# A two-layer graph attention kernel: a side value behind each head's 96 columns, an earlier first table, and projections of 480 and 288 columns

**Trace summary.** One profiled execution on the slowest core, in us unless ns is written; L12 is line 12 of the kernel. 1 busy time (PEld: TensorE's weight loads), 2 busy tenths in 40 slices (PEclk: granted clock), 3 DMA queues, 4 the chain that ended last, 5 costly groups with the idle time before them and its releaser, 6 DMA issues.

```text
span 1152.5 us, 14595 instructions
## 1 busy us (share of the span) xinstructions
PE 958.4 (83%) x4110; PEld 633.0 (55%) x4110; DVE 989.4 (86%) x1487; ACT 525.8 (46%) x1646; POOL 657.7 (57%) x542
## 2 busy tenths in 40 slices
PE   5999288899888898888899999667777777778995
PEld 3655266566555566555588755333444444444885
DVE  6675599999999999999897664399999999998965
ACT  2000267777776777777681310034444444444012
POOL 1176578888888888888300002157777777772000
PEclk9899599999999999999999999879999999999998
DMA  8322657777776777766400514258888888884201
GB/s 283 111 58 63 216 153 197 202 197 195 197 200 181 198 198 197 195 197 199 148 6 1 177 57 166 78 187 280 280 280 280 267 289 277 281 276 132 88 28 40
DMA packets 46670, 203.15 MB, mean 176 GB/s; under 512 B 9192, under 2 KB 9818, under 8 KB 46378
## 3 DMA queue, kind: packets, MB, share of 16 engines
q0 software_dynamic: 35776, 170.96, 49.4%
q1 hardware_dynamic: 10856, 31.73, 7.7%
HBM read 190.43 MB, written 12.23 MB: 176 GB/s over the span
## 4 chain that ended last, share of the span: by engine, by line
DVE 30%; PE 28%; issue 19%; POOL 18%; DMA 2%; ACT 2%; DVEq 1%; SPq 0%; ACTq 0%; POOLq 0%
POOL gring L528 15%; DVE z L1006 13%; PE ps L1272 13%; PE ps L1405 10%; DVE z L1054 7%; POOL fring L533 3%; PE ps L1372 2%; DVE lgt L1024 1%; DVE lgt L1028 1%; DMA gring<-fs_table,srcq 1%; PE ps L1408 1%; DMA fring<-fd_table,dstrow 1%; DVE gmax L1031 1%; DVE stats L742 1%; DVE z L1059 0%
## 5 line engine op out<-in xcount | busy, mean ns | idle before, releaser
L528 POOL DMA_INDIRECT gring<-fs_table,srcq x344 | 439.6, 1278 | 253.2 <-DMA fs_table<-vres 135.9
L1372 PE MATMUL ps<-gring,lnwb 128*128 128x388 f32 x688 | 237.8, 499 | 87.7 <-ACT lnwb L620 87.7
L1372 PE MATMUL ps<-gring,ident 128*128 128x388 f32 x688 | 256.1, 507 | 52.5 <-POOL gring L556 36.7
L612 ACT ACTIVATE gring<-gring 128x96 f32<-128x96 f32 x1024 | 276.7, 360 | 1.4
L1372 PEld LDWEIGHTS ps<-gring,lnwb 128*128 128x128 f32 x688 | 128.1, 191 | 195.7 <-ACT lnwb L620 85.4
L1372 PEld LDWEIGHTS ps<-gring,ident 128*128 128x128 f32 x688 | 121.9, 192 | 163.1 <-POOL gring L556 61.5
L1006 DVE TENSOR_TENSOR z<-gring,fring 128x1552 f32<-128x1552 f32 x86 | 153.4, 1784 | 17.1 <-DMA fring<-fd_table,dstrow 11.8
L1059 DVE SCALAR_TENSOR_TENSOR z<-z,a 128x770 f32<-128x770 f32 x172 | 158.5, 959 | 1.5
L1006 DVE TENSOR_TENSOR z<-gring,ps 128x1540 f32<-128x1540 f32 x86 | 150.8, 1754 | 9.8 <-ACT ps L628 9.6
L1054 DVE SCALAR_TENSOR_TENSOR z<-z,a 128x1536 f32<-128x1536 f32 x86 | 152.3, 1771 | 2.9
L1405 PE MATMUL ps<-vres,gring 128*128 x564 | 144.5, 396 | 3.0 <-POOLq L583 1.0
(11 more groups left out here) (261 smaller groups left out, 863.8 us busy)
## 6 DMA issues: line engine op xcount, KB each, us to landing
gring<-fs_table,srcq POOLq DMA_INDIRECT x344, 4.7
fs_table<-vres SPq DMA_DIRECT2D x10, 388.0 KB, 2.7
fd_table<-vres SPq DMA_DIRECT2D x10, 388.0 KB, 2.5
gring<-in_L_gnn_W1s_dram SPq DMA_DIRECT2D x1, 2304.0 KB, 10.4
vres<-in_L_gnn_W1d_dram SPq DMA_DIRECT2D x1, 2304.0 KB, 18.3
gring<-in_L_gnn_Wos_dram SPq DMA_DIRECT2D x1, 2304.0 KB, 8.4
vres<-in_L_gnn_Wod_dram SPq DMA_DIRECT2D x1, 2304.0 KB, 11.8
h_saved<-vres SPq DMA_DIRECT2D x1, 1920.0 KB, 8.8
```

What stands on the lines that cost most here:

```text
L528: po.indirect_dma_start(gring[:, u, j, :], None, fs_table[l], bass.IndirectOffsetOnAxis(ap=srcq[:, t, j:j + 1], axis=0))\
L612: last = nc.scalar.activation(part, part, ACT.Copy, scale=gring[:, u, j, D + h:D + h + 1])
L1372: last = mm(ps[:, 2 * u + hf, 0:HALF], by, gring[:, u, j, hf * HALF:(hf + 1) * HALF], start=(at == 0), stop=(at == G - 1), skip_group_chec ...
```

**Old kernel.**

| what | before |
|---|---|
| profiled execution: its own time / its span | 1154.31 us / 1152.5 us |
| mean granted TensorE clock | 0.969 |
| busy over the span: PE / DVE / ACT / POOL | 958.4 / 989.4 / 525.8 / 657.7 us |
| 130 to 560 us (most of the first layer's edge loop), busy: PE / DVE / ACT / POOL | 375.87 / 412.63 / 312.17 / 354.98 us |
| 690 to 740 us (second layer's tables), busy: PE / DVE | 48.30 / 23.70 us |
| 740 to 1060 us (most of the second layer's edge loop), busy: PE / DVE | 234.03 / 306.60 us |

**Reference program.**

```python
def gatv2(x, src, dst, Ws, bs, Wd, bd, attn):
    H, D = attn.shape
    fs = (x @ Ws + bs).reshape(-1, H, D)
    fd = (x @ Wd + bd).reshape(-1, H, D)
    e = leaky_relu(fs[src] + fd[dst], 0.2)
    logits = einsum('ehd,hd->eh', e, attn)
    m = segment_max(logits, dst, num_segments=N)
    ex = exp(logits - m[dst])
    denom = segment_sum(ex, dst, num_segments=N)
    alpha = ex / denom[dst]
    return elu(segment_sum(alpha[:, :, None] * fs[src], dst, num_segments=N))

h0 = maximum(layernorm(x), 0)
h = gatv2(h0, src, dst, W1s, b1s, W1d, b1d, attn1).reshape(N, 768)    # 8 heads
h = layer_norm(h + h0, ln1_w, ln1_b)
out = gatv2(h, src, dst, Wos, bos, Wod, bod, attno).reshape(N, 768)   # 1 head
return x + layer_norm(out, lno_w, lno_b)
```

**Patch.**

- First layer's rows are laid out as 8 times 97 columns: the 96 of a head, then its side value. The reduction of edges 2 and 3 runs over 97 columns and writes the logits, and L1028 is gone. In the fold, the first slice takes the last 17 columns of each head, and the small matmul is gone. The save of a sum takes three ScalarE instructions, which put the data and the side values apart again.
- The projection of a table is cut at column 480 instead of 384. The last table of each layer is stored in two parts, the first when its first 480 columns are done.
- In the second layer the first table is made after the last chunk's mean, before its ELU and its normalisation. The constants of the second layer are made after the one-hot matrices. The memset of the side columns of all four table buffers is gone, and the side value is 0.25 times a product with 0.8 times the attention vector.

```diff
-        redu = sb("redu", [P, 2, H1])
+    HD = D // H1
+    CUT = HD * -(-5 * H1 // 8)
+    SPANS = ((0, CUT), (CUT, D))
@@ SyncE, stores of the tables
+                    cut = 0
+                    if n == 2 * NC - 1:
+                        cut = CUT if l else CUT // HD * (HD + 1)
+                        sp.wait_ge(half_ready, l + 1)
+                        sp.dma_start(to[c * P:(c + 1) * P, 0:cut], tbl[:, n % 4, 0:cut]).then_inc(tbl_stored[n % 4], 16)
                     sp.wait_ge(tbl_ready, 2 * NC * l + n + 1)
-                    sp.dma_start(to[c * P:(c + 1) * P, :], tbl[:, n % 4, :]).then_inc(tbl_stored[n % 4], 16)
+                    sp.dma_start(to[c * P:(c + 1) * P, cut:ROW], tbl[:, n % 4, cut:ROW]).then_inc(tbl_stored[n % 4], 16)
@@ ScalarE, save (first layer)
-                nc.scalar.activation(row[:, 0:HALF], ps[:, b, 0:HALF], ACT.Copy)
-                nc.scalar.activation(row[:, HALF:ROW], ps[:, b + 1, 0:HALF], ACT.Copy).then_inc(sum_saved[l], 1)
+                for k in range(2):
+                    nc.scalar.activation(row[:, k * (D // 2):(k + 1) * (D // 2)].rearrange("p (h d) -> p h d", d=HD),
+                                         data_of(ps[:, b + k, 0:HALF]), ACT.Copy)
+                nc.scalar.activation(row[:, D:ROW].rearrange("p (k h) -> p k h", k=2),
+                                     ps[:, b:b + 2, 0:HALF].rearrange("p k (h d) -> p k h d", d=HD + 1)[:, :, :, HD],
+                                     ACT.Copy).then_inc(sum_saved[l], 1)
@@ VectorE, table
-                for hf in range(2):
-                    at = slice(hf * wide, (hf + 1) * wide)
+                for hf, (a, z1) in enumerate(SPANS):
...
                     ve.wait_ge(proj_mm, 2 * (2 * NC * l + n) + hf + 1)
-                    tt(tbl[:, k, at], ps[:, b + hf, 0:wide], bias[:, m, at], ALU.add).then_inc(proj_read, 1)
+                    tt(to, shaped(ps[:, b + hf, 0:wide]), shaped(bias[:, m, a:z1]), ALU.add).then_inc(proj_read, 1)
                     ve.wait_ge(proj_read, 2 * (2 * NC * l + n) + hf + 1)
-                    step(tt(tmp[:, at], tbl[:, k, at], a02[:, at], ALU.mult))
+                    step(tt(shaped(tmp[:, a:z1]), to, shaped(by[:, a:z1]), ALU.mult))
+                    last = nc.vector.reduce_sum(side, shaped(tmp[:, a:z1]), axis=AX.X)
+                    if hf == 0 and n == 2 * NC - 1:
+                        last.then_inc(half_ready, 1)
@@ VectorE, logits (first layer)
-                    r23 = mark(nc.vector.tensor_reduce(redu[:, :, :],
-                                                       z[:, 2:4, 0:D].rearrange("p j (h d) -> p j h d", h=H),
+                    r23 = mark(nc.vector.tensor_reduce(lgt[:, 2:4, :],
+                                                       z[:, 2:4, :].rearrange("p j (h d) -> p j h d", h=H),
                                                        axis=AX.X, op=ALU.add))
                     ve.wait_ge(folded, t + 1)
                     nc.vector.tensor_reduce(lgt[:, 0:2, :],
-                                            ps[:, 6, 0:2 * D // FOLD].rearrange("p (j h n) -> p j h n", j=2, h=H),
+                                            ps[:, 6, 0:2 * H * FW].rearrange("p (j h n) -> p j h n", j=2, h=H),
                                             axis=AX.X, op=ALU.add).then_inc(fold_read, 1)
+                    ve.wait_ge(fold_read, t + 1)
                     need(r23)
-                    g23 = mark(tt(lgt[:, 2:4, :], redu[:, :, :], z[:, 2:4, D:ROW], ALU.add))
-                    ve.wait_ge(fold_read, t + 1)
-                    need(g23)
@@ VectorE, relu_weigh
-                two = z[:, 2 * half:2 * half + 2, 0:D]
-                return nc.vector.scalar_tensor_tensor(two, two, 0.0, bc(a08[:, 0:D], 1, 2), ALU.max, ALU.mult)
+                two = z[:, 2 * half:2 * half + 2, :].rearrange("p j (h d) -> p j h d", h=H1)[:, :, :, 0:HD]
+                by = bc(a08[:, 0:D].rearrange("p (h d) -> p h d", h=H1), 1, 2)
+                return nc.vector.scalar_tensor_tensor(two, two, 0.0, by, ALU.max, ALU.mult)
@@ VectorE, end of make_hots, and nodes between the means and the rows of a group
+                if l == 0:
+                    table_consts(1)
...
+                    if g == 2 and l == 0:
+                        table(1, 0)
                     for c in group:
...
-                if l == 0:
-                    table_consts(1)
...
-                for n in range((3, 0)[l], 2 * NC):
+                for n in range((3, 1)[l], 2 * NC):
@@ TensorE, project
-                for hf in range(2):
+                for hf, (a, z1) in enumerate(SPANS):
                     for k in range(KC):
-                        last = mm(ps[:, b + hf, 0:D // 2], hT[:, k, c * P:(c + 1) * P],
-                                  (ws, wd[l])[m][:, k, hf * (D // 2):(hf + 1) * (D // 2)],
+                        last = mm(ps[:, b + hf, 0:z1 - a], hT[:, k, c * P:(c + 1) * P], (ws, wd[l])[m][:, k, a:z1],
                                   start=(k == 0), stop=(k == KC - 1))
@@ TensorE, fold
-                    mm(to, ident[:, :], parts[:, 0, :, :], start=True, stop=False, skip_group_check=True)
-                    mm(to[:, :, 0], ident[:, :], z[:, j, D:ROW], start=False, stop=False, skip_group_check=True)
-                    for f in range(1, FOLD):
-                        last = mm(to, ident[:, :], parts[:, f, :, :], start=False, stop=(f == FOLD - 1),
-                                  skip_group_check=True)
+                    mm(to, ident[:, :], rows[:, :, HD + 1 - FW:HD + 1], start=True, stop=False, skip_group_check=True)
+                    for f in range(FOLD - 1):
+                        last = mm(to[:, :, 0:FW - 1], ident[:, :], rows[:, :, f * (FW - 1):(f + 1) * (FW - 1)],
+                                  start=False, stop=(f == FOLD - 2), skip_group_check=True)
```

More of the change, by code:

```diff
@@ L35, in gnn_kernel @@
     HALF = ROW // 2
+    HD = D // H1
+    CUT = HD * -(-5 * H1 // 8)
+    SPANS = ((0, CUT), (CUT, D))
+    assert ROW == H1 * (HD + 1) and H1 % 2 == 0
     EP = 125
@@ L291, in gnn_kernel @@
         tbl_ready = sem("tbl_ready")
+        half_ready = sem("half_ready")
         tbl_stored = [sem(f"tbl_stored{k}") for k in range(4)]
@@ L331, in gnn_kernel @@
         BY_ACT = 4
-        PER = (6, 4)
+        PER = (5, 4)
         FOLD = 6
+        FW = HD // FOLD + 1
         ORDER = ((0, 1, 3, 2), (0, 1, 2, 3))
@@ L368, in stored_count, with by_head, data_of, side_of @@
             earlier = len(range(k, 2 * NC, 4)) * l
-            return 16 * (earlier + len(range(k, n, 4)))
+            halves = (l + (n == 2 * NC)) if k == (2 * NC - 1) % 4 else 0
+            return 16 * (earlier + halves + len(range(k, n, 4)))
         def kept(c):
             return fflat[:, c * D:(c + 1) * D] if c < RING else zflat[:, (c - RING) * D:(c - RING + 1) * D]
+        def by_head(row):
+            return row.rearrange("p (h d) -> p h d", d=HD + 1)
+        def data_of(row):
+            return by_head(row)[:, :, 0:HD]
+        def side_of(row):
+            return by_head(row)[:, :, HD]
         def gmx(l):
@@ L554, in weigh3 @@
                 po.wait_ge(exp_done[0], t + 1)
-                row = gring[:, t % RING, j, 0:D].rearrange("p (h d) -> p h d", h=H1)
-                nc.gpsimd.tensor_tensor(row, row, bc(gring[:, t % RING, j, D:D + H1], 2, D // H1), ALU.mult)\
+                row = gring[:, t % RING, j, :]
+                nc.gpsimd.tensor_tensor(data_of(row), data_of(row), bc(side_of(row), 2, HD), ALU.mult)\
                     .then_inc(prod3_ready, 1)
@@ L604, in weigh @@
                 if l == 0:
-                    nc.scalar.activation(gring[:, u, :, D:D + H1], dlt[:, u, :, :], ACT.Exp).then_inc(exp_done[l], 1)
+                    sides = gring[:, u, :, :].rearrange("p g (h d) -> p g h d", h=H1)[:, :, :, HD]
+                    nc.scalar.activation(sides, dlt[:, u, :, :], ACT.Exp).then_inc(exp_done[l], 1)
                     act.wait_ge(exp_done[l], t + 1)
@@ L610, in weigh @@
                         for h in range(H1):
-                            part = gring[:, u, j, h * (D // H1):(h + 1) * (D // H1)]
+                            at = h * (HD + 1)
+                            part = gring[:, u, j, at:at + HD]
                             last = nc.scalar.activation(part, part, ACT.Copy,
-                                                        scale=gring[:, u, j, D + h:D + h + 1])
+                                                        scale=gring[:, u, j, at + HD:at + HD + 1])
                         last.then_inc(prod_ready[l], 1)
@@ L633, in save @@
                 row = vres[:, ds(t, 1), :].rearrange("p a n -> p (a n)")
-                nc.scalar.activation(row[:, 0:HALF], ps[:, b, 0:HALF], ACT.Copy)
-                nc.scalar.activation(row[:, HALF:ROW], ps[:, b + 1, 0:HALF], ACT.Copy).then_inc(sum_saved[l], 1)
+                if l:
+                    nc.scalar.activation(row[:, 0:HALF], ps[:, b, 0:HALF], ACT.Copy)
```

(65 more changed lines are left out.)

**Forecast.** It took VectorE to bound the first edge loop and TensorE the start of the second layer's projections; 10.5 + 3.9 + 1.4 = 15.8 us, from 1158.84 to 1143 us, between 1134 and 1154.

**Effect.** The edit cost 0.72% of the run time.

The changed kernel takes 1166.76 us (median of four runs, 1164.4 to 1167.74) against 1158.8 us before (median of four, 1153.96 to 1161.32). The ratio is 1.0072, 95% interval 1.0052 to 1.0091: it is slower by 0.7%, and the forecast was 1143 us.

The account below looks back on a forecast made before the run.

Parts of the forecast that it names:

- What VectorE loses there shortens the run: First layer's edge loop: VectorE, busy 412.63 of 430 us, sets the pace, so work removed from it saves time.
- The small add had 406 ns on average: First edge loop: L1028's 406 ns average overstates its length, because it overlaps the end of the reduction L1024.
- The size of the loop's gain: First edge loop: 0.23 us saved less 0.03 us, taken as 0.25 us net for 43 trips, near 10.5 us.
- The gap that the maximum keeps behind the reduction: First edge loop: without L1028, L1031 follows L1024's 0.41 us by 0.15 us, starting at about 0.57 us, not 0.80.
- The second layer's first table: Start of second layer's projections: making this table earlier removes TensorE's 2.21 us idling and speeds 24 matmuls; 3.9 us saved.
- The tail: Last half table to gather, each layer: narrower VectorE instructions and a smaller last store save 0.7 us, 1.4 us in both.
- The forecast's strongest way to a slower end: First edge loop: L1054 15% slower on 96-column pieces, giving 1166 us; called unlikely; slower by over 1% had chance 0.06.

Follow-up runs that it names:

- the tables' part alone: Kernel before with only the change's stores, tables, projections and node parts; first layer's rows, fold, save and logits as before: 1151.56 us, ratio 0.9953.
- the idle sum behind the subtraction: Changed kernel plus an unread VectorE sum over 256 constant columns after each first-loop trip's last subtraction: 1153.74 us, ratio 0.9969 to the kernel before.

**Why the prediction was wrong.**

The main cause: GpSimd and VectorE make each other wait in the first edge loop, and the small add that the change took out (L1028, the side values of edges 2 and 3) was what took this wait at a harmless place. Behind it a reduction and a subtraction still stood ahead of VectorE's next large add, and in their time GpSimd's gather got in. Without it the subtraction, the last instruction before the large add, waits until GpSimd's weighting ends (1.00 us instead of 0.19), the add starts ahead of the gather, and the gather takes 2.44 us instead of 0.98. The trip went from 9.89 us (10.40 in every third) to 10.58 us, the loop from 428.2 to 444.7 us. With an unread add of the same size put back at the same place, and all else of the change left in, the kernel took 1151.2 us instead of 1166.8, and its loop 428.2 us.

The parts of the forecast:

- "What VectorE loses there shortens the run", because VectorE was busy for 412.63 of 430 us and GpSimd only for 354.98. This is the step that failed. The share of 83% hid that in the trip shown GpSimd went from one instruction to the next with gaps of issue only (0.02, 0.16 and 0.30 us), and that its 0.95 us gathers were stretched to 1.4 to 1.7 us because they ended some 0.8 us after VectorE's large instructions. The two engines were coupled, and GpSimd had no slack. The timeline of both engines over one trip, laid side by side, shows this before the change.
- The small add had 406 ns on average, and the forecast put what was too much in it down to overlap with the reduction ahead. Most of it was the wait for GpSimd: L1028 takes 0.17 us where nothing blocks it, 0.32 us in most trips, where it ends with the weighting, and 1.57 us in three. The forecast took the longer mean for time to be saved.
- The size of the loop's gain, 0.23 us less 0.03 us a trip and 10.5 us in all with an allowance. The gap that the maximum keeps behind the reduction was taken as 0.15 us, and it is 0.23 us. So the maximum starts 0.66 us after the reduction instead of 0.80 us: 0.14 us less 0.02 us for the wider reduction. With GpSimd's weighting ahead of its destination gather, the changed trip is 9.77 us against 9.89 us, which is this 0.12 us; 43 trips make 5 us. With this GpSimd order in both kernels the loop takes 419.4 us against 425.1 us. So even without the new waits the loop would have given 5 to 7 us and not 10.5.
- The second layer's first table, 3.9 us, was right: TensorE's third group of projection matmuls has no wait of 2.21 us and takes 7.91 us instead of 9.65 us. The tail, 0.7 us a layer, was right in the second layer: 4.39 us instead of 5.19 us from the last part of a table to the gather. In the first layer the traces don't show it: with the tables' part alone put into the kernel before, 7.89 us pass there instead of 8.03 us, GpSimd is busy with source gathers for most of that time, and the loop's first subtraction starts no earlier (136.96 for 136.92 us). This part alone took 5.5 us off (3.6 to 7.4 by the interval), against 5.3 us forecast.
- The forecast's strongest way to a slower end was a slower maximum-and-multiply instruction (L1054) on pieces of 96 columns, with 1166 us. That instruction takes 1771 ns in both kernels. The measured 1166.8 us is next to this figure by coincidence; the mechanism was another.

The wait itself was shown from both sides. In the changed kernel the subtraction of 32 values takes 999 ns (median) and ends with GpSimd's weighting; with its first operand in PSUM it takes 192 ns, and the large add behind it takes 2.48 us instead of 1.77 us. The kernel's time did not move (1166.2 us). With GpSimd's weighting ahead of the destination gather the weighting falls under two reductions, nobody waits for it, and the changed kernel takes 1142.4 us. That this is next to the 1143 us forecast without the exchange is coincidence too: the exchange itself gives a few us (1155.2 for 1157.8 us in the kernel before), and the loop's part gives 5.7 to 7.2 us and not 10.5.

The Trainium skill, "SBUF — State Buffer", section "Who interferes with whom", has this rule: a VectorE instruction with two SBUF inputs and a GpSimd instruction that reads SBUF exclude each other for the length of the one that began, and a reduction never takes part. The traces agree on both points: 1.00 us for a subtraction of 0.19 us under the weighting, and reductions of 1.77 us that run beside it at full pace.

Not shown: why a gather is released 0.8 us before its end and needs VectorE's large instruction to be over. That it reads its indices from SBUF at its start would fit; no run took that read away. Also not shown is whether the changed kernel would keep the good order if it once had it: an estimate from the trips shown, 0.37 us less the 0.14 us by which the maximum comes earlier, still leaves the gather 0.23 us ahead of the add. No run started it in that order.

**What to carry to other kernels.**

When GpSimd and VectorE share a loop, draw one trip of both on one time axis before you count an instruction as a gain: an engine that is busy for 83% of the time but has no gap except issue has no slack, and a short instruction may be what lets the other engine in. Ask which instruction takes the wait for the other engine, and what stands behind it. Look for the order in which GpSimd's arithmetic falls under VectorE's reductions or single-input work; here that exchange was worth 24 us in the changed kernel, over three times the 5.7 to 7.2 us that the whole loop part of the change brought in the good order. If taking work off the busiest engine makes a kernel slower, put an unread instruction of the same size back: it separates the instruction's place in time from everything else in the change.

**What the runs showed of the hardware.**

- An indirect gather whose own time is 0.95 us ended 0.81 to 0.86 us after the large VectorE instruction with two SBUF inputs that had started ahead of it, in all 313 such cases between 140 and 560 us before and after the change, and so took up to 2.50 us. One that started ahead of the large add took 0.98 to 0.99 us, at 0.37 us ahead in the kernel before and still at 0.15 us ahead in the one with the idle sum behind the subtraction. The Trainium skill, "SBUF — State Buffer", section "Who interferes with whom", infers that an add of two SBUF tensors leaves the making of DMA descriptors alone; these gathers do wait for such adds, and here the measurement decides.
- The order between the two engines locks in and repeats: 10.57 to 10.60 us in 38 successive trips of the changed kernel between 155 and 558 us, from one destination gather to the next. The kernel before kept its own pattern of 9.89, 9.89 and 10.40 us but for the first three trips, the last, and two at 340 us (11.65 and 11.14 us), and went back to it.
- TensorE's mean granted clock in the first loop fell from 0.99 to 0.95 of 2.4 GHz with the longer trip, while the engine's busy share fell from 88% to 82% (375.97 of 428.2 us, 365.89 of 444.7 us). With the small add put back, or with GpSimd's order exchanged, it was 0.99 again. The lower clock did not make the trips longer: the one from 377.80 us had 0.84 and the one from 388.37 us 1.00, and they took 10.57 and 10.58 us.
